# A vision-transformer layer on one core: attention scores in 64-row halves, LayerNorm by 128 tokens, the router for seven of nine token tiles ahead of the last two, the token table on VectorE, and the biases b2 and sb2 as a contracted row

## The chip, the cores and the metric

The kernel runs on one core of a Trainium2 chip. The metric is the device time of one execution in microseconds (us). Time before: 248.84 us, the median of three runs (248.74 to 249.63).

## What is computed

32 images are cut into 36 patches each (1152 tokens of 768 inputs) and embedded into D = 256. Attention has 16 heads of 16 columns, works within each image, is causal, and has a sigmoid in place of a softmax. Queries, keys and values are the tokens times signs. A LayerNorm follows, then a mixture of 8 experts (hidden size 352, 2 experts for each token) beside one shared expert, and a second LayerNorm. Cut to what matters:

```
h = patches @ W.T + b
Q, K, V = h * sign(bv_q), h * sign(bv_k), h * sign(bv_v)        # 16 heads x 16
attn = where(causal, sigmoid(Q K^T * SCALE * 4), 0);  h1 = layernorm(h + attn V)
scores = softmax(h1 @ gate_w.T); idx = top_2(scores + gate_b); rw = scores at idx
expert(x) = silu((x @ w1 + b1) * (x @ w3 + b3)) @ w2 + b2
out = layernorm(h1 + sum_k rw_k * expert_k(h1) + shared_expert(h1))
```

## The kernel before

All work is written out by hand for each engine, with semaphores between the engines; each engine executes its own list in order. There are five stages.

**Embedding.** The tokens come in four chunks of 8 images (288 tokens). ScalarE rounds a chunk's patches to `patch_hi`, and VectorE (`rest_of_chunk`) and, for the second half of chunks 2 and 3, GpSimd (L483) subtract to get `patch_lo`. TensorE multiplies high and low parts (`embed`, L1066). ScalarE keeps the result in `hT` (`keep_hT`). VectorE and GpSimd then begin on the query operands.

**Attention.** NA = 16 tiles of two images (TT = 72 tokens). The head of a query is selected by a mask over the 128 partitions: `qx[c]` holds the embedding's half c times the sign, once for each of its 8 heads, with zeros outside the head. VectorE builds c = 0 (`queries`, L761, one instruction for each tile) and GpSimd c = 1 (`second_queries`, L474). On TensorE a tile is, in this order: `scores` (for each c a causal mask L1102 and the products L1106, for two images), `to_tokens` (L1114), `z_transpose` of the tile before (L1137), `attend` (L1127), `h1_transpose` of an earlier tile (L1144) and, where a tile of 128 tokens is complete, `logits` (L1154). ScalarE makes `sigmoid` of the scores (L574) and copies `h1T`. VectorE does `values` (L771), `residual` (L781) and the LayerNorm's `statistics`, `moments` and `normalise` for 72 tokens at a time; GpSimd makes the inverse deviation (L455, L458).

**Routing.** VectorE takes the logits of NT = 9 tiles of 128 tokens to a softmax, to ranks (`compare`, `select`), to slots (`find_slots`), and to the one-hot tables `at_pos` (`positions`) and `ids`; the products with part numbers in `ids` are made by GpSimd (L524 to L529). TensorE's `prefix` counts ahead of `find_slots`, and `slot_tokens` (L1266) multiplies the two tables into the list of token numbers `idx`. GpSimd gathers rows by it. Meanwhile TensorE computes the shared expert in UF = 7 units (`shared_up`, L1226) and five tiles of `shared_down` (L1247). A unit i writes one of two pairs of PSUM banks, so `shared_up(i)` waits for VectorE's `shared_gate(i - 2)`; `shared_down(0)` waits for the silu of units 0 to 2 on ScalarE.

**Experts.** R = 25 tiles of 128 routed rows pass through `x_transpose`, `up` (L1180), `hid_transpose` (L1189) and `down` (L1200). **Tail:** the sum of three parts for each token, the second LayerNorm and the store.

Before the routing, the 16 tiles of 72 normalised rows are stored to DRAM and loaded back as `resid` in tiles of 128 rows; GpSimd adds the bias sb2 to them (L500). b2 is added by VectorE in `keep_y`.

## Time and profile before

| | |
|---|---|
| median of three runs | 248.84 us |
| the profiled execution: its own time | 249.97 us |
| its span in the trace | 248.2 us |
| busy: TensorE, VectorE, ScalarE, GpSimd | 92%, 55%, 38%, 45% |
| mean granted TensorE clock | 0.979 |

The span runs from the first to the last instruction that the trace shows. Busy shares are means over stages with different limits, so they say little by themselves. Clocks are shares of 2.4 GHz: 1.00 is 2.4 GHz and 0.50 is 1.2 GHz, the two levels that occur. Rows of the timeline merge instructions of one kind: start, duration, engine, line, operation, output<-input, count, and in brackets the idle time ahead of them with what ended it.

### The profile page before, as it was taken

How to read it: one execution, taken by the hardware profiler on the slowest of the kernel's cores; microseconds unless marked ns; L12 is line 12 of the kernel's file. 1: busy time of each engine (PE TensorE's matmuls, PEld its weight loads, DVE VectorE, ACT ScalarE, POOL GpSimd, SP SyncE). 2: the span in 40 equal slices, each digit the busy share in tenths (PEclk: the TensorE clock that was granted, in tenths of full speed). 3: DMA queues.
4: the chain of work that ended last, by engine and by line, in shares of the span. 5: the costliest groups of instructions: out<-in, count | busy, mean ns of one | idle time of the engine just before them, and what ended most of it. 6: DMA issues, size and time to landing. Idle time of an engine off the chain costs nothing.

```text
span 248.2 us, 5651 instructions
## 1 busy us (share of the span) xinstructions
PE 228.6 (92%) x1673; PEld 166.4 (67%) x1674; DVE 137.7 (55%) x327; ACT 95.2 (38%) x210; POOL 112.6 (45%) x149
## 2 busy tenths in 40 slices
PE   6989989999999989499999999999999999999880
PEld 6878845666666655267677777777777777776770
DVE  2599167777776599933534453535353544433491
ACT  4654545555553541103346242424233333331023
POOL 8439038777672145731334444445353534133042
PEclk9999999999999999959999999999999999999997
DMA  6899999700010399001011212221212222011735
GB/s 195 272 363 314 322 325 325 232 25 26 26 28 26 88 340 409 33 23 35 30 45 63 63 63 63 63 63 63 63 63 63 63 56 71 21 42 42 250 136 190
DMA packets 22497, 30.96 MB, mean 125 GB/s; under 512 B 2992, under 2 KB 18832, under 8 KB 22352
## 3 DMA queue, kind: packets, MB, share of 16 engines
q1 hardware_dynamic: 20080, 24.17, 30.6%
q0 software_dynamic: 2400, 6.56, 8.6%
q8 instruction: 11, 0.18, 0.3%
q14 instruction: 6, 0.05, 0.1%
HBM read 25.09 MB, written 5.64 MB: 124 GB/s over the span
## 4 chain that ended last, share of the span: by engine, by line
PE 46%; DVE 1%; ACT 1%; issue 1%; POOL 1%; POOLq 0%
PE ps_lo L1180 22%; PE ps_hi L1200 13%; PE ps_hi L1189 3%; PE ps_lo L1226 2%; PE ps_hi L1167 2%; PE ps_lo L1348 1%; PE ps_hi L1247 1%; PE ps_hi L1348 1%; PE ps_hi L1343 0%; DVE hT_acc L1025 0%; DVE stats L1032 0%; POOL rstd L545 0%; ACT gath L681 0%; DVE work L901 0%; ACT work L624 0%
## 5 line engine op out<-in xcount | busy, mean ns | idle before, releaser
L1180 PE MATMUL ps_lo<-w,xT 128*128 x200 | 63.2, 459 | 0.3 <-ACT xT L653 0.3
L1180 PEld LDWEIGHTS ps_lo<-w,xT 128*128 128x128 f32 x200 | 37.7, 189 | 18.0 <-issue 0.6
L516 POOL DMA_INDIRECT y_rows<-yb,dest x25 | 24.7, 987 | 44.0 <-DVE yb L889 44.0
L873 DVE TENSOR_TENSOR work<-ps_lo,scratch 128x352 f32<-128x352 f32 x50 | 23.9, 520 | 32.6 <-PE ps_lo L1180 32.6
L508 POOL DMA_INDIRECT gath<-h_rows,idx x25 | 24.4, 975 | 29.5 <-PE ps_hi L1167 21.2
L1200 PE MATMUL ps_hi<-w2s,hidT 128*128 x150 | 36.6, 380 | 0.0
L1200 PEld LDWEIGHTS ps_hi<-w2s,hidT 128*128 128x128 f32 x150 | 26.7, 191 | 2.6
L1226 PE MATMUL ps_lo<-h1T,w 128*128 128x384 f32 (+1 forms) x72 | 27.3, 526 | 0.6 <-DVE work L901 0.6
L653 ACT ACTIVATE xT<-ps_hi 128x256 f32<-128x256 f32 x25 | 9.6, 382 | 46.2 <-PE ps_hi L1167 46.2
L574 ACT ACTIVATE scratch<-ps_lo 36x576 f32<-36x576 f32 x32 | 20.6, 645 | 16.4 <-PE ps_lo L1106 15.9
L474 POOL TENSOR_TENSOR scratch<-hT_acc,sel_qk 128x576 f32<-128x576 f32 x16 | 20.1, 1261 | 13.6 <-DVE sel_qk L753 7.8
L889 DVE TENSOR_TENSOR yb<-ps_hi,scratch 128x256 f32<-128x256 f32 x25 | 10.6, 425 | 27.2 <-PE ps_hi L1200 26.5
L1226 PEld LDWEIGHTS ps_lo<-h1T,w 128*128 128x128 f32 (+1 forms) x72 | 13.6, 197 | 10.0 <-issue 5.0
L1106 PE MATMUL ps_lo<-scratch,hT_acc 128*36 128x288 f32 x128 | 20.2, 406 | 0.0
L659 ACT ACTIVATE work<-work 128x352 f32<-128x352 f32 x25 | 12.4, 497 | 19.1 <-DVE work L881 19.1
L761 DVE TENSOR_TENSOR scratch<-hT_acc,sel_qk 128x576 f32<-128x576 f32 x16 | 16.3, 1016 | 0.6
L1247 PE MATMUL ps_hi<-w2s,gath 128*128 128x256 f32 (+1 forms) x54 | 12.9, 384 | 2.5 <-DVE hT_acc L908 1.5
L881 DVE TENSOR_TENSOR work<-work 128x352 f32<-128x352 f32 x25 | 13.1, 525 | 3.3 <-DVE work L873 1.9
L1247 PEld LDWEIGHTS ps_hi<-w2s,gath 128*128 128x128 f32 (+1 forms) x54 | 10.0, 190 | 5.8 <-issue 2.5
L458 POOL TENSOR_TENSOR rstd<-var_eps,half_neg 72x1 f32<-72x1 f32 x16 | 12.6, 785 | 1.2
L1189 PE MATMUL ps_hi<-ident,work 128*128 128x128 f32 (+1 forms) x75 | 12.3, 273 | 0.0
L796 DVE TENSOR_SCALAR htok<-ps_hi,mv,rstd 72x256 f32 (+1 forms) x16 | 8.6, 538 | 6.3 <-POOL rstd L458 6.3
(173 smaller groups left out, 367.6 us busy)
## 6 DMA issues: line engine op xcount, KB each, us to landing
...
```

The costliest lines, as they stand in the source:

```text
L474: nc.gpsimd.tensor_tensor(*query_operands(t, u, 1), ALU.mult).then_inc(q1_ready, 1)
L508: nc.gpsimd.indirect_dma_start(out=xg[:, r % 2, :], out_offset=None, in_=h1_dram, in_offset=bass.IndirectOffsetOnAxis(ap=idx[:, r:r + 1], ...
L516: nc.gpsimd.indirect_dma_start(out=y_dram, out_offset=bass.IndirectOffsetOnAxis(ap=dest[:, r:r + 1], axis=0), in_=yb[:, r % 2, :], in_offs ...
L574: nc.scalar.activation(att[u][keys, :, queries].rearrange("p (c h) q -> p c h q", c=C), ps_lo[keys, C * u:C * (u + 1), 0:HPC * IMG].rearra ...
L761: v.tensor_tensor(*query_operands(t, u, 0), ALU.mult).then_inc(q_ready, 1)
L873: v.tensor_tensor(dst, ps_lo[:, u * 2 + i, 0:HID], b13[:, bass.ds(e * H2 + i * HID, HID)], ALU.add).then_inc(done, 1)
L1106: last = mm(banks[i], hT[:, c, at:at + IMG], qx[t % 2][:, c, :, i * IMG:(i + 1) * IMG], start=False, stop=True)
L1180: last = mm(ps_lo[:, u * 2 + i, 0:HID], xT[:, u, c * P:(c + 1) * P], w13[:, c, bass.ds(e * H2 + i * HID, HID)], start=(c == 0), stop=(c == ...
L1189: last = nc.tensor.transpose(ps_hi[0:m, 1, j * P:(j + 1) * P], hid[:, u, s:s + m], ident[:, :])
L1200: last = mm(routed_y_bank(r), hidT[0:m, u, j, :], w2s[0:m, j, bass.ds(e * D, D)], start=(j == 0), stop=(j == NHC - 1))
L1226: last = mm(ps_lo[0:rows, 2 * u + j, 0:GT], w13[:, c, at:at + rows], h1T[:, c, g * GT:(g + 1) * GT], start=(c == 0), stop=(c == C - 1))
L1247: last = mm(y_bank(t), hsT[0:m, g % 2, j, x:x + P], w2s[0:m, j, SH * D:(SH + 1) * D], start=(j == 0), stop=(j == NHC - 1))
```

## The change

- **Scores.** The 128 partitions are two halves of 64, and each half has its own 4 heads (HPP = 4) in the query operand. A tile's scores are now 4 mask products (two halves, two images) and 8 products of 64 rows and 144 columns, in place of 4 and 4 of 128 rows and 288 columns; the two halves write different PSUM banks. The query operand is built for a chunk of 8 images at once: on VectorE as four `tensor_scalar` of 288 columns, on GpSimd as one `tensor_tensor` of 1152. `scores(0)` moves from ahead of the last chunk's embedding to behind it.
- **LayerNorm.** `residual` writes a full-width transposed tensor, and `z_transpose`, the statistics, `normalise`, `h1_transpose` and `keep_h1T` work on 9 tiles of 128 tokens in place of 16 of 72. The normalised rows stay in `resid`, so that the reload and GpSimd's L500 are gone.
- **Routing.** The router's steps run for seven tiles first and for the last two behind them; `prefix` counts in two parts. GpSimd's products for `ids` go to VectorE, the number of free slots comes from integer arithmetic, and `positions` is 18 instructions of 128 columns in place of 2 of 1152.
- **Biases.** b2 and sb2 are row 97 of the last part of w2, against a row of ones; `keep_y` becomes a copy.

```diff
+        LAST_OF = [-(-P * (n + 1) // TT) - 1 for n in range(NT)]
+
+        def norm_tile(t):
+            return LAST_OF.index(t) if t in LAST_OF else None
...
+            def second_queries(n):
                 pool.wait_ge(sel_ready_qk, 1)
...
-            second_queries(0, 0)
+                pool.wait_ge(hT_ready, C * (n + 1))
+                if n >= 2:
+                    pool.wait_ge(scores_done, CT * (n - 1))
+                nc.gpsimd.tensor_tensor(*query_operands(n, 1, 0, HPP), ALU.mult).then_inc(q1_ready, 1)
 
...
-                                        ALU.add).then_inc(resid_ready, 1)
+                second_queries(n - POOL_FROM)
+            pool.wait_ge(embed_done, C * len(CHUNKS))
+            pool.wait_ge(q1_ready, 2)
+            link(nc.gpsimd.memset(hidT[TAIL:TAIL + 1, :, NHC - 1, :], 1.0))
+            nc.gpsimd.memset(hsT[TAIL:TAIL + 1, :, NHC - 1, :], 1.0).then_inc(ones_ready, 1)
+            pool.wait_ge(ones_ready, 1)
+            for n in range(NT):
+                k = (LAST_OF[n] + 1) // CT + 1
+                if 2 <= k < len(CHUNKS) and (n == 0 or (LAST_OF[n - 1] + 1) // CT + 1 < k):
+                    second_queries(k)
+                inverse_deviation(n)
...
-            nc.gpsimd.memset(ids[:, 0:NT, 2 * R:3 * R], 0.0)
-            pool.wait_ge(in_tile_ready, 1)
-            nc.gpsimd.tensor_tensor(ids[:, :, 0:R], in_tile,
-                                    part_f[:, :].unsqueeze(1).broadcast_to([P, TOP * NT, R]), ALU.mult)
-            for k in range(TOP):
-                nc.gpsimd.tensor_tensor(ids[:, k * NT:(k + 1) * NT, R:2 * R], in_tile[:, k * NT:(k + 1) * NT, :],
-                                        iota_f[:, 0:NT].unsqueeze(2).broadcast_to([P, NT, R]), ALU.mult)
-            nc.gpsimd.tensor_copy(ids[:, NT:2 * NT, 2 * R:3 * R], in_tile[:, NT:2 * NT, :]).then_inc(ids_ready, 1)
-            pool.wait_ge(h1_stored, 16 * NA)
...
+            def queries(n, a, b):
+                if n >= 2:
+                    dve.wait_ge(scores_done, CT * (n - 1))
+                out, x, _ = query_operands(n, 0, a, b)
+                for i in range(b - a):
+                    v.tensor_scalar(out[:, i, :, :], x[:, i, :, :], sel_qk[:, 0, a + i:a + i + 1], None,
+                                    ALU.mult).then_inc(q_ready, 1)
...
+            def tile(t):
+                last = t + 1 == NA
+                n = norm_tile(t - 1)
+                if n is not None:
+                    statistics(n)
+                if t + 1 < NA:
+                    values(t + 1)
+                if n is not None:
+                    moments(n)
+                n = norm_tile(t - 2)
+                if n is not None:
+                    normalise(n)
+                k, step = t // CT + 1, t % CT
+                if 2 <= k < len(CHUNKS) and step < 2:
+                    queries(k, step * HPP // 2, (step + 1) * HPP // 2)
+                residual(t)
+                if last:
+                    normalise(NT - 2)
...
             dve.wait_ge(hT_ready, C)
-            queries(0, 0)
+            queries(0, 0, HPP)
             rest_of_chunk(3)
-            queries(1, 1)
+            dve.wait_ge(hT_ready, C * 2)
+            queries(1, 0, HPP)
             dve.wait_ge(hT_ready, C * len(CHUNKS))
-            values(0, 0, P)
...
-                v.tensor_tensor(yb[:, u, :], routed_y_bank(r), b2b[:, bass.ds(e * D, D)],
-                                ALU.add).then_inc(y_ready, 1)
+                v.tensor_copy(yb[:, u, :], routed_y_bank(r)).then_inc(y_ready, 1)
...
+                v.tensor_copy(lo_f[:, :], slot_lo[:, :])
+                link(v.tensor_tensor(in_tile, iota_row[:, 0:R].unsqueeze(1).broadcast_to([P, TOP * NT, R]),
+                                     slot_hi[:, :].unsqueeze(2).broadcast_to([P, TOP * NT, R]), ALU.is_equal))
+                v.tensor_scalar(ids[:, :, 0:R], in_tile, part_f[:, :], None, ALU.mult)
+                v.tensor_tensor(ids[:, :, R:2 * R], in_tile, code_b[:, :].unsqueeze(2).broadcast_to([P, TOP * NT, R]),
+                                ALU.mult).then_inc(ids_ready, 1)
...
             def positions(k):
-                last = v.tensor_tensor(at_pos[:, k * NT:(k + 1) * NT, :],
-                                       iota_b[:, :].unsqueeze(1).broadcast_to([P, NT, P]),
-                                       lo_b[:, k * NT:(k + 1) * NT].unsqueeze(2).broadcast_to([P, NT, P]),
-                                       ALU.is_equal)
-                if k == TOP - 1:
-                    last.then_inc(at_pos_ready, 1)
+                for i in range(k * NT, (k + 1) * NT):
+                    last = v.tensor_scalar(at_pos[:, i, :], iota_b[:, :], lo_f[:, i:i + 1], None, ALU.is_equal)
...
+            shift(0, 0, EARLY)
+            moments(NT - 1)
+            softmax(0, 0, EARLY)
+            normalise(NT - 1)
             dve.wait_ge(sbias_loaded, 16)
             shared_gate(0)
-            normalise(NA - 1, 1)
+            select(0, EARLY)
+            weigh(0, EARLY)
+            shift(1, EARLY, NT)
+            softmax(1, EARLY, NT)
+            select(EARLY, NT)
+            weigh(EARLY, NT)
             shared_gate(1)
-            softmax()
-            compare()
+            find_slots()
+            positions(0)
+            positions(1)
             shared_gate(2)
-            select()
+            keep_shared(0)
             shared_gate(3)
-            find_slots()
-            keep_shared(0)
+            find_tokens()
+            find_experts()
+            keep_shared(1)
             shared_gate(4)
-            positions(0)
-            keep_shared(1)
-            positions(1)
+            find_rows()
             shared_gate(5)
             keep_shared(2)
-            find_experts()
-            find_tokens()
...
+            def scores(t):
+                u, n = t % 2, t // CT
                 if t >= 2:
                     pe.wait_ge(sig_done, TI * (t - 1))
+                pe.wait_ge(q_ready, HPP * (n + 1))
+                pe.wait_ge(q1_ready, n + 1)
+                rows = [slice(p * PR, (p + 1) * PR) for p in range(PAIRS)]
+                keys = [slice(i * PL, i * PL + IMG) for i in range(TI)]
+                for p in range(PAIRS):
+                    for i in range(TI):
+                        mm(ps_lo[keys[i], PAIRS * u + p, 0:C * HPP * IMG].rearrange("k (x q) -> k x q", q=IMG),
+                           ident_bf[rows[p], p * PR:p * PR + IMG],
+                           mask_bf[rows[p], :].unsqueeze(1).broadcast_to([PR, C * HPP, IMG]), start=True, stop=False)
                 for c in range(C):
-
-                    pe.wait_ge((q_ready, q1_ready)[c], t + 1)
-                    banks = [ps_lo[i * PL:i * PL + IMG, C * (t % 2) + c, 0:HPC * IMG].rearrange(
-                        "p (h q) -> p h q", h=HPC) for i in range(TI)]
-                    for i in range(TI):
-                        mm(banks[i], ident_bf[:, 0:IMG], mask_bf[:, :].unsqueeze(1).broadcast_to([P, HPC, IMG]),
-                           start=True, stop=False)
-                    for i in range(TI):
-                        at = (t * TI + i) * PL
-                        last = mm(banks[i], hT[:, c, at:at + IMG], qx[t % 2][:, c, :, i * IMG:(i + 1) * IMG],
-                                  start=False, stop=True)
-                    last.then_inc(scores_done, 1)
-
-            def to_tokens(t, rows):
+                    for p in range(PAIRS):
+                        for i in range(TI):
+                            at, q = (t * TI + i) * PL, (t % CT * TI + i) * IMG
+                            last = mm(ps_lo[keys[i], PAIRS * u + p, c * HPP * IMG:(c + 1) * HPP * IMG].rearrange(
+                                          "k (a q) -> k a q", a=HPP),
+                                      hT[rows[p], c, at:at + IMG], qx[n % 2][rows[p], c, :, q:q + IMG],
+                                      start=False, stop=(c == C - 1))
+                last.then_inc(scores_done, 1)
...
-                pe.wait_ge(at_pos_ready, 1)
                 pe.wait_ge(ids_ready, 1)
                 for i in range(TOP * NT):
-                    last = mm(ps_hi[:, 2, 0:4 * R], at_pos[:, i, :], ids[:, i, :], start=(i == 0),
+                    if i % NT == 0:
+                        pe.wait_ge(at_pos_ready, i // NT + 1)
+                    last = mm(ps_hi[:, 2, 0:3 * R], at_pos[:, i, :], ids[:, i, :], start=(i == 0),
                               stop=(i == TOP * NT - 1))
                 last.then_inc(index_done, 1)
...
             for t in range(NA):
-                if t >= 3:
-                    h1_transpose(t - 3, TT)
+                n = norm_tile(t - 3)
+                if n is not None:
+                    h1_transpose(n)
                 if t + 1 < NA:
-                    if t >= 1:
-                        scores(t + 1, rows[t + 1])
-                    if t >= 3:
-                        pe.wait_ge(v_ready, t + 1)
-                        logits(t - 3)
-                    to_tokens(t + 1, rows[t + 1])
+                    scores(t + 1)
+                    to_tokens(t + 1)
                 else:
-                    pe.wait_ge(weights_loaded, 16 * 4 * NE)
+                    pe.wait_ge(weights_loaded, 16 * (4 * NE + 2))
                     shared_up(0, [0])
-                if t >= 1:
-                    z_transpose(t - 1, (t - 1) % 2, TT)
-                attend(t, t % 2, rows[t])
-            h1_transpose(NA - 3, TT)
+                n = norm_tile(t - 1)
+                if n is not None:
+                    z_transpose(n)
+                attend(t)
+                n = norm_tile(t - 4)
+                if n is not None and t + 1 < NA:
+                    pe.wait_ge(v_ready, t + 2)
+                    logits(n)
...
+            h1_transpose(NT - 2)
             pe.wait_ge(v_ready, NA)
-            logits(NA - 4)
-            h1_transpose(NA - 2, TT)
-            logits(NA - 3)
-            shared_up(1)
-            h1_transpose(NA - 1, TT)
-            logits(NA - 2)
-            logits(NA - 1)
+            for n in range(LOGITS, NT - 1):
+                logits(n)
+            shared_up(1, [0])
+            h1_transpose(NT - 1)
+            shared_up(1, [1])
+            logits(NT - 1)
             shared_up(2)
+            prefix()
             shared_up(3)
             shared_down(0)
-            prefix()
             shared_up(4)
+            slot_tokens()
             shared_down(1)
             shared_up(5)
             shared_down(2)
-            slot_tokens()
             for i in range(6, UF):
                 shared_up(i)
```

Three places in the lists of instructions follow. First VectorE at the end of the embedding, before and after (L753 and L751 make the signs, L722 and L718 are `rest_of_chunk`, L761 is `queries`):

```order
L753 TENSOR_SCALAR sel_qk<-own_head,sgn_qk 128x8 x2
L722 TENSOR_TENSOR first_lo<-gath,first_hi 128x3x288
L761 TENSOR_TENSOR scratch<-hT_acc,sel_qk 128x576
L722 TENSOR_TENSOR patch_lo<-gath,patch_hi 128x864
L761 TENSOR_TENSOR scratch<-hT_acc,sel_qk 128x576
```

```order
L751 TENSOR_SCALAR sel_qk<-own_head,sgn_qk 128x4 x2
L718 TENSOR_TENSOR first_lo<-gath,first_hi 128x3x288
L761 TENSOR_SCALAR scratch<-hT_acc,sel_qk 128x288 x4
L718 TENSOR_TENSOR patch_lo<-gath,patch_hi 128x864
L761 TENSOR_SCALAR scratch<-hT_acc,sel_qk 128x288 x4
```

Four instructions of `queries` now stand where one stood, ahead of the rest of chunk 3. GpSimd in the same place, before and after (L474 and L484 are `second_queries`, L483 and L491 its part of chunks 2 and 3):

```order
L474 TENSOR_TENSOR scratch<-hT_acc,sel_qk 128x576
L483 TENSOR_TENSOR first_lo<-gath,first_hi 128x3x288
L474 TENSOR_TENSOR scratch<-hT_acc,sel_qk 128x576
L483 TENSOR_TENSOR patch_lo<-gath,patch_hi 128x864
L474 TENSOR_TENSOR scratch<-hT_acc,sel_qk 128x576
```

```order
L469 MEMSET scratch 128x1152
L491 TENSOR_TENSOR first_lo<-gath,first_hi 128x3x288
L484 TENSOR_TENSOR scratch<-hT_acc,sel_qk 128x1152
L491 TENSOR_TENSOR patch_lo<-gath,patch_hi 128x864
L484 TENSOR_TENSOR scratch<-hT_acc,sel_qk 128x1152
```

The first `second_queries` moves behind chunk 2, and each is twice as long. Second, TensorE over one attention tile with everything in it, before and after:

```order
L1144 MATMUL ps_hi<-ident,htok 128x72 x2
L1102 MATMUL ps_lo<-mask_bf,ident_bf 36x288 x2
L1106 MATMUL ps_lo<-scratch,hT_acc 36x288 x2
L1102 MATMUL ps_lo<-mask_bf,ident_bf 36x288 x2
L1106 MATMUL ps_lo<-scratch,hT_acc 36x288 x2
L1154 MATMUL ps_hi<-gwT,h1T 128x8 x2
L1114 MATMUL ps_hi<-ident,hT_acc 128x128 x2
L1137 MATMUL ps_hi<-ident,scratch 72x128 x2
L1127 MATMUL ps_hi<-scratch 32x72 x16
```

```order
L1152 MATMUL ps_hi<-ident,resid 128x128 x2
L1103 MATMUL ps_lo<-mask_bf,ident_bf 36x288 x4
L1110 MATMUL ps_lo<-scratch,hT_acc 36x144 x8
L1120 MATMUL ps_hi<-ident,hT_acc 128x128 x2
L1145 MATMUL ps_hi<-ident,h1T 128x128 x2
L1135 MATMUL ps_hi<-scratch 32x72 x16
```

Scores become one group of masks and one of products; the transposes (L1152, L1145) come in 9 of the 16 tiles. Third, TensorE in the routing (L1226 and L1232 are `shared_up`, L1247 and L1255 `shared_down`, L1266 and L1285 `slot_tokens`), before from `prefix` on, and after:

```order
L1257 MATMUL ps_hi<-sel,ones_bf 128x8
L1226 MATMUL ps_lo<-h1T,w 128x384 x4
L1247 MATMUL ps_hi<-w2s,gath 128x256 x3
L1226 MATMUL ps_lo<-h1T,w 96x384 x4
L1247 MATMUL ps_hi<-w2s,gath 128x256 x3
L1266 MATMUL ps_hi<-gath 128x100 x18
L1226 MATMUL ps_lo<-h1T,w 128x384 x4
L1247 MATMUL ps_hi<-w2s,gath 128x256 x6
```

```order
L1265 MATMUL ps_hi<-sel,ones_bf 128x8
L1232 MATMUL ps_lo<-h1T,w 128x384 x4
L1255 MATMUL ps_hi<-w2s,gath 128x256 x3
L1232 MATMUL ps_lo<-h1T,w 128x384 x4
L1285 MATMUL ps_hi<-gath 128x75 x18
L1255 MATMUL ps_hi<-w2s,gath 128x256 x3
L1232 MATMUL ps_lo<-h1T,w 96x384 x4
L1255 MATMUL ps_hi<-w2s,gath 128x256 x3
```

`prefix` now stands ahead of unit 3 and the first `shared_down`, which stood ahead of it, and `slot_tokens` ahead of the second and third `shared_down` and unit 5, which stood ahead of it.

## Rows read from the trace of the kernel before

**Rows 1.** Stages: busy time of each engine, granted clock (PEclk), DMA share.

```profile
32.97:77.90 44.93, 44.48 (x762) 27.95 (x761) 33.66 (x101) 21.82 (x41) 28.99 (x41) 1.00 0.42 124
78.53:114.72 36.19, 30.37 (x137) 19.60 (x132) 25.89 (x61) 10.87 (x20) 13.99 (x14) 0.91 0.46 159
105.84:111.66 5.82, 5.82 (x25) 3.94 (x26) 1.75 (x8) 0.18 (x1) 2.17 (x2) 0.50 0.09 25
```

**Rows 2.** Timeline of TensorE, one attention tile.

```profile
69.72 0.34 PE L1144 MATMUL ps_hi<-ident,htok 72*128 72x72 f32 x2
69.99 0.30 PE L1102 MATMUL ps_lo<-mask_bf,ident_bf 128*36 128x288 bf16 x2
70.13 0.65 PE L1106 MATMUL ps_lo<-scratch,hT_acc 128*36 128x288 f32 x4
70.61 0.29 PE L1102 MATMUL ps_lo<-mask_bf,ident_bf 128*36 128x288 bf16 x2
...
71.32 0.61 PE L1154 MATMUL ps_hi<-gwT,h1T 128*128 128x8 f32 x4
71.78 0.41 PE L1114 MATMUL ps_hi<-ident,hT_acc 128*128 128x128 f32 x2
72.03 0.38 PE L1137 MATMUL ps_hi<-ident,scratch 128*72 128x128 f32 x2
72.35 0.71 PE L1127 MATMUL ps_hi<-scratch 128*32 128x72 f32 x32
72.98 0.34 PE L1144 MATMUL ps_hi<-ident,htok 72*128 72x72 f32 x2
```

**Rows 3.** Chain that ended last, expert tiles: start, us, what.

```profile
127.33 2.37 PE ps_lo L1180 x8
...
131.54 2.37 PE ps_lo L1180 x8
```

**Rows 4.** Timeline of TensorE, last chunk's embedding and first `attend`.

```profile
25.21 0.40 PE L1066 MATMUL ps_hi<-patch_hi,first_lo 128*128 128x288 f32 x1
...
30.16 0.30 PE L1102 MATMUL ps_lo<-mask_bf,ident_bf 128*36 128x288 bf16 x2
...
32.97 0.71 PE L1127 MATMUL ps_hi<-scratch 128*32 128x72 f32 x32
```

**Rows 5.** Timeline of VectorE and GpSimd in chunk 2, then GpSimd in attention.

```profile
17.07 1.74 DVE L722 TENSOR_TENSOR first_lo<-gath,first_hi 128x864 fp32r<-128x864 f32 x1 [0.41 <-ACT first_hi L595]
...
17.88 2.83 POOL L483 TENSOR_TENSOR first_lo<-gath,first_hi 128x864 fp32r<-128x864 f32 x1
18.73 2.60 DVE L761 TENSOR_TENSOR scratch<-hT_acc,sel_qk 128x576 f32<-128x576 f32 x1
...
47.38 1.14 POOL L474 TENSOR_TENSOR scratch<-hT_acc,sel_qk 128x576 f32<-128x576 f32 x1
```

**Rows 6.** Timeline of GpSimd's L500, then of VectorE's routing steps.

```profile
90.48 5.55 POOL L500 TENSOR_TENSOR htok<-htok,scratch 128x768 f32<-128x768 f32 x3 [8.42 <-DMA htok<-h_rows]
...
86.51 0.23 DVE L842 TENSOR_TENSOR probs<-lex,lrec 128x72 f32<-128x72 f32 x1
...
90.08 0.76 DVE L857 TENSOR_TENSOR gath<-gath 128x576 f32<-128x576 f32 x1
...
91.66 0.90 DVE L859 TENSOR_SCALAR sel<-rank 128x72 bf16<-128x72 f32 x1
92.48 3.84 DVE L861 TENSOR_SCALAR hot<-rank 128x72 f32<-128x72 f32 x2
```

**Rows 7.** Timeline of ScalarE at the first sigmoid.

```profile
25.38 1.28 ACT L574 ACT_TABLE_LOAD   x1 [0.88 <-PE ps_lo L1106]
26.67 1.32 ACT L574 ACTIVATE scratch<-ps_lo 36x576 f32<-36x576 f32 x2
```

**Rows 8.** Timeline of TensorE in the routing.

```profile
84.91 5.38 PE L1226 MATMUL ps_lo<-h1T,w 128*96 128x384 f32 x16
...
105.84 1.66 PE L1266 MATMUL ps_hi<-gath 128*128 128x100 bf16 x18 [2.77 <-POOL gath L529]
```

444 lines of the change are left out of this document (206 added, 238 removed).

## The prediction

> **What bounds the kernel now.** I read the stages first, then TensorE's timeline in each, and last what each engine does while TensorE stands still. In attention TensorE is busy for 44.5 of 44.9 us [rows 1]: one tile follows the other with no gap, and a tile costs what its groups cost in sequence [rows 2]. The expert tiles are as dense: one starts 4.21 us after the other [rows 3], 25 times, and no part of the change shortens them. Between them lies the routing, from the end of the last `attend` (78.53) to the first `x_transpose` (114.72): 36.2 us, in which TensorE is busy 30.4 [rows 1] and stands still 5.8, most of it for VectorE's tables and GpSimd's products for `ids` (2.8 us [rows 8]). There the clock falls to half for 5.8 us while TensorE is busy [rows 1], which costs another 2.9. So the bound is TensorE's own work, except in the routing, where it is VectorE's chain.
>
> **Expert tiles and tail: 0.** w2 with 97 rows in place of 96 has as many columns to stream, and `keep_y`, as a copy from PSUM, lies where VectorE waits for TensorE anyway. b2b, sb2 and the reload of 1152 KB are off the queue; the two loads of b1 and b3 are needed only by the first expert tile. If the cover were gone, `keep_y` would have 4.21 us for each tile.
>
> **Attention: -10.9.** The scores of a tile cost 1.33 us (69.99 to 71.32), two groups of a mask and of products for two images, 0.62 and 0.71 [rows 2]. Eight instructions of 352 columns take 2.37 us, 0.296 each [rows 3], so one of 288 columns takes 0.242 alone, and four in sequence 0.97; but the four of L1106 start 0.48 before the next mask [rows 2]. The two images write different partitions and overlap by two. `attend` shows the same more weakly: 32 instructions of 72 columns would be 1.94 in sequence and take 0.63, an overlap of 3.1 [rows 2]. The new form asks for an overlap of four, of which two are halves of the rows, and no row of this trace has those. Bounds: with it, a tile's scores cost one group, 0.71; without it, 1.33 as before. I take 0.71, since both rows of split work overlap nearly fully. The Trainium skill, TensorEngine Tiling (Array Packing), Key Properties, says that tiles operate independently and that 64x64 gives four of them; this stands by itself, since no row shows it for rows.
>
> Between the starts of attend(0) and attend(15) TensorE will issue 15 `attend` of 0.63, 14 `scores` of 0.71, 14 `to_tokens` of 0.28, 8 `z_transpose` of 0.32, 7 `h1_transpose` of 0.27, 6 `logits` of 0.46 and half a unit of 1.3 (a unit is 2.6 to 2.7, half of 5.38 [rows 8]): 9.5 + 9.9 + 3.9 + 2.6 + 1.9 + 2.8 + 1.3 = 31.9. A tile is then 2.1 on average, so others come into view. ScalarE needs 1.31 for two sigmoids [rows 7] and is covered. VectorE is the next late one: `h1_transpose` waits for `normalise`, which stands behind `values`, about 1.0 after `to_tokens`, where `attend` ends 0.63 after it; four times no `logits` lies between (0.4 each), and two `logits` wait for `values` behind `statistics` (0.2 each). That is 2.1. 34.0 in place of 44.9.
>
> **Start: +5.5.** By its count of instructions this edit costs VectorE less than before; its place is what costs, and it is the term I trust least. In chunk 2 VectorE's L722 began at 17.07 and took 1.74, GpSimd's L483 began at 17.88 and took 2.83, to 20.71, and VectorE's L761 began at 18.73 and took 2.60, to 21.33, just 0.62 after GpSimd's end [rows 5]. They took turns: each waited for the whole instruction of the other. A `tensor_scalar` does so as well: while GpSimd ran three L500 from 90.48 to 96.03 (1.85 each), L859 ended 0.2 after the first, and the two L861 of 72 columns took 3.84 together, one for each of the other two [rows 6]. The four new `queries` stand ahead of the rest of chunk 3, and GpSimd has four instructions queued there. So: L718 ends at 18.05; GpSimd chunk 2, 1.9 (18.81 to 20.71 was its own part [rows 5]), to 19.95; first query 20.2; `second_queries(0)` of 1152 columns, 2.1 (twice 1.14 less one start [rows 5]), 22.3; query 22.5; GpSimd chunk 3, 24.4; query 24.65; `second_queries(1)` 26.75; last query 26.95; rest of chunk 3, 27.9. The chunk's embedding begins at 27.95 and not 25.21: +2.7 [rows 4].
>
> The row has a `tensor_scalar` with plain columns, the new one reads 8 pieces of 36. The Trainium skill, VectorE: DVE Perf Modes, "Mode 2x_2P", says that such an instruction takes both ports if the outermost dimensions are even, which 8 is, and SBUF — State Buffer, "Who interferes with whom", that the pair it shares with GpSimd is locked for the whole instruction. By that the form changes nothing; the trace agrees for the plain form, and no row has the other.
>
> TensorE stands still from 23.3 to 27.95. Before, a stretch of 2.8 us without work (after a thin one) ended at half clock and 5.82 us of work ran at it [rows 1, 8]. Here up to 2.9 would be lost, nothing at the other end; I take 2.2. Then 4.95 of embedding, `scores` 0.7, and now the table load of 1.28 and the sigmoids of 1.31 come behind it, where before the load lay under the embedding [rows 4, 7]: attend(0) 3.4 after the embedding, not 2.8, +0.6. Together 2.7 + 2.2 + 0.6 = 5.5.
>
> **Routing: +2.6.** Counted from the end of attend(15). A linked step on 72 columns starts every 0.26, one on 576 every 0.79 [rows 6], so one on 448 costs 0.65. The softmax of seven tiles waits for the exponents at 4.6 (behind a table load of 1.28), and `normalise` of the last tile stands behind it: 6.2. TensorE has nothing from 4.1 on: 2.1 idle. `shared_gate(0)`, five steps of 0.65, `weigh`, and some 15 small steps for the last two tiles: the second selection is ready at 13.9, TensorE idle from 11.0: 2.9. Unit 3 waits for `shared_gate(1)`, which stands behind `weigh`, at 15.0: 0.9. Then `find_slots` (3.5) and 18 `positions` (0.11 each, 2.0) lie ahead of `shared_gate(2)`; unit 2's silu is ready at 21.6, and `shared_down(0)`, next on TensorE after unit 3 (to 17.6), waits for it: 4.0. Idle 9.9 against 5.8, +4.1. What the early start, the freed GpSimd (4 us of waiting at L859 and L861, 2.8 at `ids`) give is inside these times: it goes to a wait for the shared expert's gates. The clock: 2.9 was lost before; it may fall again at 11 to 15, and be back before the dense part, or at 17.6, so 0 to 2.9; I take 1.5, -1.4.
>
> **Sum.** 5.5 - 10.9 + 2.6 = -2.8 on the profiled execution's 249.97 (span 248.2 and 1.8 around it), which lay 1.1 over the median of 248.84: **246.0**.
>
> **Rivals.** (A) The `queries` don't take turns with GpSimd, because of the pieces. For: no row has the form. Against: all plain forms wait. The embedding of chunk 3 then begins at 23.3 (-4.7), without a cold clock (-2.2): 239.1. (B) The clock stays up at the start and in the routing (-2.2 - 1.5): 242.3. Against it speaks that less idle time sufficed before [rows 1, 8]. (C) The halves of the rows don't overlap, and the kernel is slower: 14 `scores` cost 0.62 more, 8.7, of which the 2.1 of waits for VectorE and some start slack are absorbed, +6.9: 252.9. It decides above about 1.16 us for a tile's scores, where 250.1 is passed. For it: no row of this kind. Against: both other splits overlap.
>
> **How the numbers follow.** Likeliest, as summed: 0.50, own range 243 to 249.5 (clock terms 0 to 2.9, attention's waits 0 to 4). A 0.20, B 0.15, C 0.08, others 0.07. The range 237.5 to 250.5 leaves out C and the edges of A. This kernel's runs tell a change from none at about 0.5%, 1.2 us: faster than 247.6 are A, B, 0.33 of the 0.50 and 0.02 of the others, 0.70; same are 0.11 and 0.03, 0.14; slower 0.06, 0.02 and C, 0.16.
>
> **What would show it.** L761 in the first `queries` lasting about 2 us each, beside GpSimd's; the last chunk's first L1066 near 28; the tile's scores at 0.7; attend(0) to attend(15) at 34; an idle stretch of some 4 us ahead of the first `shared_down`, ended by a silu; the same 4.21 for an expert tile. It is wrong if the first L1066 of chunk 3 starts at 23 to 24, if scores cost over 1.1, or if the time from the last `attend` to the first `x_transpose` is under 36.

## The result and the profile after

The changed kernel takes **252.74 us** (median of 6 runs, 249.99 to 253.75), the kernel before 249.00 in the runs beside it (248.44 to 249.63): 1.0117 times as long, 95% interval 1.0083 to 1.0151. It is slower, by a little over 1%. The ratios in this document leave out runs that took over 1.5% longer than the fastest of the same kernel (here 253.75), so they differ a little from the quotients of the medians. I had forecast 246.0, with a range of 237.5 to 250.5. The profiled execution took 253.06 (span 251.3); against the 249.97 of before (span 248.2) that is +3.1, where my sum gave -2.8.

The stages of the new kernel, as in [rows 1] (stretch, length, busy time and instructions of PE, PEld, DVE, ACT and POOL, granted clock, DMA share, GB/s): attend(0) to attend(15), then the end of attend(15) to the first `x_transpose`.

```profile
37.16:76.29 39.13, 35.60 (x847) 25.34 (x847) 18.61 (x72) 21.94 (x37) 9.58 (x16) 0.96 0.28 89
76.93:117.78 40.85, 32.18 (x135) 20.47 (x131) 24.94 (x95) 11.19 (x20) 3.70 (x6) 0.87 0.25 84
```

attend(0) starts 4.2 later (37.16 for 32.97), attention is 5.8 shorter (39.13 for 44.93), the routing 4.7 longer (40.85 for 36.19). What follows the first `x_transpose` takes 133.5 in both (251.3 - 117.78 and 248.2 - 114.72). 4.2 - 5.8 + 4.7 = 3.1, the whole difference. The waits of TensorE between 14 and 125 us (line, who ended the wait, total, times, longest) show where it stood still; I call such a stretch a stand:

```profile
PE ps_hi L1066 <- DVE patch_lo L718: 4.4, 1, 4.4
PE ps_hi L1255 <- ACT gath L623: 3.3, 1, 3.3
PE ps_hi L1274 <- DVE sel L858: 2.7, 1, 2.7
PE ps_hi L1135 <- issue: 2.5, 1, 2.5
PE ps_hi L1152 <- DVE resid L795: 2.0, 2, 1.6
PE ps_hi L1135 <- ACT scratch L570: 1.4, 1, 1.4
PE ps_lo L1232 <- DVE work L900: 0.9, 1, 0.9
```

All but one of these I had written down. That one is 2.50 us in the middle of attend(2), for which no engine released anything. The timeline of TensorE there (start, duration, operation, idle time before it):

```profile
40.84 0.45 PE L1135 MATMUL ps_hi<-scratch 128*32 128x72 f32 x15
43.80 0.47 PE L1135 MATMUL ps_hi<-scratch 128*32 128x72 f32 x17 [2.50 <-issue]
44.20 0.36 PE L1103 MATMUL ps_lo<-mask_bf,ident_bf 64*36 64x288 bf16 x4
44.35 1.18 PE L1110 MATMUL ps_lo<-scratch,hT_acc 64*36 64x144 f32 x16
...
46.08 1.19 PE L1135 MATMUL ps_hi<-scratch 128*32 128x72 f32 x32
```

An `attend` has 32 matmuls and its waits stand ahead of the first. It breaks off after 15, and soon after it goes on, the scores and the next `attend` run at half clock (1.18 and 1.19, elsewhere 0.66 and 0.71).

### The profile page after: what moved, and what is told of

Same layout as the page of the kernel before. It is cut to its first block and busy times, and to the rows that moved or that the text cites. A ratio compares the mean times of both kernels' runs of the same rounds, so it can differ in the third digit from the quotient of the medians.

```text
span 251.3 us, 5419 instructions
## 1 busy us (share of the span) xinstructions
PE 222.1 (88%) x1775; PEld 166.4 (66%) x1776; DVE 124.5 (50%) x341; ACT 94.5 (38%) x204; POOL 82.5 (33%) x118
## 5 line engine op out<-in xcount | busy, mean ns | idle before, releaser
L1232 PE MATMUL ps_lo<-h1T,w 128*128 128x384 f32 (+1 forms) x72 | 28.7, 542 | 0.9 <-DVE work L900 0.9
L1232 PEld LDWEIGHTS ps_lo<-h1T,w 128*128 128x128 f32 (+1 forms) x72 | 14.2, 203 | 10.5 <-issue 6.2
L1255 PE MATMUL ps_hi<-w2s,gath 128*128 128x256 f32 (+1 forms) x54 | 14.4, 415 | 4.7 <-ACT gath L623 4.4
L1255 PEld LDWEIGHTS ps_hi<-w2s,gath 128*128 128x128 f32 (+1 forms) x54 | 10.7, 205 | 7.9 <-ACT gath L623 5.5
L1135 PE MATMUL ps_hi<-scratch 128*32 128x72 f32 x512 | 12.0, 235 | 3.9 <-issue 2.5
L889 DVE COPY yb<-ps_hi 128x256 f32<-128x256 f32 x25 | 10.6, 425 | 8.2 <-PE ps_hi L1206 8.2
L773 DVE TENSOR_TENSOR scratch<-ps_hi,scratch 128x128 f32<-128x128 f32 x32 | 7.7, 281 | 13.3 <-PE ps_hi L1120 13.3
L1135 PEld LDWEIGHTS ps_hi<-scratch 128*32 128x32 f32 x512 | 9.0, 113 | 7.0 <-issue 5.5
L473 POOL TENSOR_TENSOR var_eps<-mv,eps 128x1 f32<-128x1 f32 x9 | 1.8, 198 | 34.5 <-DVE mv L791 34.5
L761 DVE TENSOR_SCALAR scratch<-hT_acc,sel_qk 128x288 f32<-128x288 f32 x16 | 12.2, 812 | 0.0
```

The source lines that it names most:

```text
L1135: last = mm(ps_hi[32 * g:32 * g + 32, 0, c * TT:(c + 1) * TT], vt[u][:, h * 32:(h + 1) * 32], att[u][:, (p * C + c) * HPP + a, :], start=( ...
L1232: last = mm(ps_lo[0:rows, 2 * u + j, 0:GT], w13[:, c, at:at + rows], h1T[:, c, g * GT:(g + 1) * GT], start=(c == 0), stop=(c == C - 1))
L1255: last = mm(y_bank(t), hsT[0:m, g % 2, j, x:x + P], w2s[0:m, j, SH * D:(SH + 1) * D], start=(j == 0), stop=(j == NHC - 1))
```

## The experiments

Beside each other, the time of every kernel, its ratio to the kernel before with the interval, and from its profiled execution attend(0), attention (attend(0) to attend(15)) and routing (end of attend(15) to the first `x_transpose`), in us:

| kernel | median | ratio | attend(0) | attention | routing |
|---|---|---|---|---|---|
| before | 249.0 | 1 | 32.97 | 44.93 | 36.19 |
| changed | 252.74 | 1.0117 (1.0083 to 1.0151) | 37.16 | 39.13 | 40.85 |
| a_again | 252.6 | 1.0123 (1.0077 to 1.0169) | 38.85 | 38.10 | 39.60 |
| e1_rest_first | 248.4 | 0.9972 (0.9943 to 1.0001) | 30.96 | 40.40 | 39.60 |
| e2_loads_late | 249.3 | 1.0019 (0.9994 to 1.0044) | 37.19 | 35.39 | 40.75 |
| e3_gate2 | 246.6 | 0.9823 (0.9762 to 0.9884) | 37.09 | 39.52 | 35.66 |
| e4_route | 247.1 | 0.9923 (0.9895 to 0.9950) | 38.10 | 35.63 | 34.75 |
| e5_cover | 247.4 | 0.9951 (0.9926 to 0.9977) | 35.83 | 35.97 | 39.61 |
| e6_quiet | 243.2 | 0.9765 (0.9744 to 0.9785) | 31.36 | 37.17 | 39.61 |
| e7_combo | 238.0 | 0.9562 (0.9536 to 0.9588) | 30.74 | 36.63 | 33.07 |
| e8_one | 249.4 | 1.0013 (0.9988 to 1.0037) | 32.33 | 41.24 | 41.03 |
| e9_spread | 236.2 | 0.9491 (0.9451 to 0.9531) | 30.92 | 35.38 | 33.06 |
| e10_tables | 234.9 | 0.9428 (0.9388 to 0.9469) | 29.88 | 35.37 | 33.23 |
| e11_load_back | 240.5 | 0.9651 (0.9605 to 0.9697) | 29.87 | 42.79 | 31.74 |

### Is the stand in attend(2) always there? (a_again)

> The changed kernel once more, without an edit, for a second profiled execution and more times. In the first, TensorE stood still for 2.50 us in the middle of attend(2) (L1135, 41.30 to 43.80) with nothing released by any engine, while the weights' loads filled the DMA engines, and ran at half clock for 3.4 us soon after; and the times lay in two groups, 250.0 to 250.6 with a span of 248.2 and 252.5 to 253.1 with spans of 250.7 to 251.3. Theory I: the stand is in every execution and is a wait for TensorE's own instructions, which are fetched by the same DMA engines; then a stand of 2 to 3 us without a releaser is there again in attention, whatever the time. Theory II: it comes in some executions only and makes the two groups; then a profile of the 250 us group has none, and one of the 252.7 us group has it. Expected time 250 to 253.5.

The stand is there again, 2.50 us after the same 15 matmuls, at 42.98 instead of 41.30. One of its six runs took 249.55, the others 252.5 and more; so the two groups are there again too, and this profile is of the upper one; theories I and II are not told apart by it. Behind this stand the clock stays at its full level, and attention takes 38.10, 1.0 less than in the first execution.

### The rest of the last chunk ahead of the queries (e1_rest_first)

```
             rest_of_chunk(2)
+            rest_of_chunk(3)
             dve.wait_ge(hT_ready, C)
             queries(0, 0, HPP)
-            rest_of_chunk(3)
             dve.wait_ge(hT_ready, C * 2)
             queries(1, 0, HPP)
```

> VectorE makes the rest of the last chunk ahead of the four instructions of queries(0) instead of behind them; all else is as in the changed kernel. Theory (the queue of queries taking turns with GpSimd delays the last chunk's embedding): the first L1066 of the last chunk begins 2 to 3.5 us earlier than 27.04, the half clock of 27 to 31 is shorter or gone, attend(0) begins at 33.5 to 35 instead of 37.16, and the time falls by 2.5 to 4 us. Rival (the start is bound elsewhere, by the queries ahead of scores(0) or by the patches' arrival): the embedding moves, scores(0) does not, and the time falls by less than 1 us.

First the same place in the changed kernel, which answers to [rows 4, 5]: VectorE, then GpSimd and TensorE (start, duration, operation):

```profile
17.44 8.48 DVE L761 TENSOR_SCALAR scratch<-hT_acc,sel_qk 128x288 f32<-128x288 f32 x4
25.84 1.05 DVE L718 TENSOR_TENSOR patch_lo<-gath,patch_hi 128x864 fp32r<-128x864 f32 x1
...
17.29 2.15 POOL L491 TENSOR_TENSOR first_lo<-gath,first_hi 128x864 fp32r<-128x864 f32 x1 [7.53 <-ACT first_hi L592]
19.39 2.18 POOL L484 TENSOR_TENSOR scratch<-hT_acc,sel_qk 128x1152 f32<-128x1152 f32 x1
21.53 2.09 POOL L491 TENSOR_TENSOR patch_lo<-gath,patch_hi 128x864 fp32r<-128x864 f32 x1
23.59 2.17 POOL L484 TENSOR_TENSOR scratch<-hT_acc,sel_qk 128x1152 f32<-128x1152 f32 x1
...
30.59 0.34 PE L1066 MATMUL ps_hi<-patch_hi,first_lo 128*128 128x288 f32 x1
```

Four queries take 8.48 us beside four instructions of GpSimd, one turn each; when GpSimd is done (25.76), the rest of the chunk takes 1.05 and the next four queries 1.20 together. The last row is the first product at nearly full clock: the chunk began at 27.04 and ran at half clock until then. In e1 VectorE's row at that place is

```profile
19.09 1.20 DVE L718 TENSOR_TENSOR patch_lo<-gath,patch_hi 128x864 fp32r<-128x864 f32 x1 [1.63 <-ACT patch_hi L592]
20.22 8.53 DVE L761 TENSOR_SCALAR scratch<-hT_acc,sel_qk 128x288 f32<-128x288 f32 x8
```

while TensorE goes from one chunk to the next without a stand or a cold product (one at half clock): attend(0) starts at 30.96, 6.2 earlier than in the first execution, where I expected 2.2 to 3.7. The queries still take turns, but nobody waits. The median falls by 4.2; the profiled execution, at 246.86, is one of the fastest. Attention took 1.3 longer and now has two stands, 2.61 in attend(2) and 0.88 two tiles later: the first came with the same instruction, 6.2 us earlier in time.

### Weights' loads late (e2_loads_late)

```
+                if e == 6:
+                    sp.wait_ge(av_done, 10)
```

ahead of an expert's loads on SP.

> The loads of the last two experts' weights wait until the tenth attend is done, so that the DMA engines have little to move from about 37 to 63 us; all else is as in the changed kernel. Theory (the stand of 2.50 us in attend(2) is an instruction fetch held up behind the weights' loads): no stand at 41 to 44, no half clock after it, attend(0) to attend(15) takes 34 to 36.5 us instead of 39.1, the time falls by 2.5 to 4 us, unless the loads hold up another fetch at 63 to 70. Rival (the stand has nothing to do with the loads): it stays at the same instruction, and the time stays within 0.5 us.

Nothing stands in attend(2) any more, the clock is full through attention, and attention takes

```profile
37.19:72.58 35.39, 33.97 (x847) 24.52 (x847) 18.41 (x72) 21.94 (x37) 9.59 (x16) 1.00 0.33 105
```

3.7 less, as expected; the time falls by 3.3. The start and the routing are those of the changed kernel.

### VectorE's and TensorE's order in the routing (e3_gate2, e4_route)

e3 moves one line:

```
             shared_gate(1)
+            shared_gate(2)
             find_slots()
             positions(0)
             positions(1)
-            shared_gate(2)
```

> VectorE does shared_gate(2) ahead of find_slots; TensorE's order is that of the changed kernel. Theory (the stand of 3.35 or 2.40 us ahead of shared_down(0) is the wait for unit 2's silu behind VectorE's tables): that stand is gone, those of 2.7 and 0.9 stay, the tables come 0.6 us later, TensorE is at half clock for less time, and the time falls by 2.5 to 4.5 us, to 248 to 250. Rival (slot_tokens then waits for the tables in its place): the stand moves to slot_tokens, and the time falls by less than 1.5 us.

The stand ahead of `shared_down(0)` is gone and none took its place; the routing falls by 5.2 to 35.66, of which 3.35 are the stand and 1.8 the clock (TensorE busy for 30.3 instead of 32.2 with the same work). The median falls by some 6, more than I expected. Its six times lie far apart (242.81, and 246.27 to 248.17), and the ratio rests on the lowest two; all six lie below the fastest run of the changed kernel (249.55), so that the edit gains is sure, and how much is not. The profiled one, 248.17, has a stand of 2.78 in attend(2).

e4 moves `shared_gate(1)` right behind `select(0, EARLY)` besides, and on TensorE

```
+                shared_up(3)
                 pe.wait_ge(sel_ready, 2)
...
             prefix()
-            shared_up(3)
-            shared_down(0)
             shared_up(4)
+            shared_down(0)
             slot_tokens()
```

> In the routing VectorE does shared_gate(1) right behind the first selection and shared_gate(2) ahead of find_slots, and TensorE does unit 3 between the two parts of the prefix and unit 4 ahead of shared_down(0); all else is as in the changed kernel. Theory (TensorE's stands of 2.71, 0.89 and 3.35 us wait for gates that stand behind tables on VectorE, and the half clock of 92 to 104 follows from them): the stands between 87 and 100 sum to 1 to 2.5 us instead of 6.95, the half clock is shorter or gone, the stretch from attend(15) to the first x_transpose falls from 40.85 to 31 to 35 us, and the time falls by 5 to 9 us. Rival (the table for the gathers is late instead, since the gates stand ahead of it): x_transpose(0) waits for its gather, and the time falls by less than 3 us.

TensorE's timeline in the routing, of the changed kernel and then of e4 (the rows of before are [rows 8]):

```profile
90.76 0.18 PE L1274 MATMUL ps_hi<-sel,before 128*128 128x16 bf16 x1 [2.71 <-DVE sel L858]
...
91.89 4.54 PE L1232 MATMUL ps_lo<-h1T,w 128*128 128x384 f32 x8 [0.89 <-DVE work L900]
99.78 2.93 PE L1255 MATMUL ps_hi<-w2s,gath 128*128 128x256 f32 x6 [3.35 <-ACT gath L623]
```

```profile
88.73 0.18 PE L1275 MATMUL ps_hi<-sel,before 128*128 128x16 bf16 x1 [0.56 <-DVE sel L858]
...
89.85 2.85 PE L1232 MATMUL ps_lo<-h1T,w 128*128 128x384 f32 x8 [0.89 <-DVE work L900]
92.53 1.46 PE L1255 MATMUL ps_hi<-w2s,gath 128*128 128x256 f32 x6
95.29 0.49 PE L1286 MATMUL ps_hi<-gath 128*128 128x75 bf16 x9 [1.30 <-DVE gath L949]
96.67 0.50 PE L1286 MATMUL ps_hi<-gath 128*128 128x75 bf16 x9 [0.89 <-DVE gath L949]
```

A unit that took 4.54 takes 2.85, a `shared_down` 1.46 for 2.93. The sum of the stands between 87 and 100 falls from 6.95 to 3.6, not to 1 to 2.5: two turned up ahead of `slot_tokens`, which now comes before its tables are ready. The rival thus holds in part, within TensorE's order, but `x_transpose(0)` does not wait for its gather. The routing falls by 6.1, the time by 5.5. This execution has no stand in attend(2), though the loads ran; more on that below.

### Cover for the clock (e5_cover)

```
             for n in range(1, len(CHUNKS)):
+                if n == 3:
+                    for _ in range(30):
+                        mm(ps_lo[:, 0, 0:D], w_hi[:, 0, 0:P], w_hi[:, 0, 0:D], start=True, stop=True)
                 embed(n)
```

> TensorE gets 30 products of 256 columns, whose result nobody reads, ahead of the last chunk's embedding, where it stands for 4.4 us in the changed kernel; all else is as there. 48 products of that embedding took 6.5 us in one execution of the changed kernel (27.04 to 33.50) and 7.6 in another (27.48 to 35.1), of which 3.4 or 6.8 us at half clock; at the full clock they take 6.3 to 6.5 at 0.131 each. Theory (the half clock follows from the stand): with the cover the last chunk begins within 0.3 us of 27.04 to 27.48 and all of it runs at the full clock, attend(0) begins at 36.0 to 36.8 and the time falls by 1 to 2.6 us. The 60 instructions more in TensorE's stream move the places where its instructions run out: the stand in the middle of attend(2) comes some 60 instructions earlier (in the scores or the attend just ahead), or not at all. Rival (the cover costs as much as the clock gives): within 0.5 us.

TensorE's timeline from the cover to the first scores:

```profile
22.67 3.76 PE L1294 MATMUL ps_lo<-first_hi 128*128 128x256 f32 x30
27.23 0.37 PE L1066 MATMUL ps_hi<-patch_hi,first_lo 128*128 128x288 f32 x1 [0.80 <-DVE patch_lo L718]
...
32.16 0.30 PE L1103 MATMUL ps_lo<-mask_bf,ident_bf 64*36 64x288 bf16 x4
```

The chunk begins 0.2 later and takes 4.93, at the full clock, where it took 6.46 in the first execution of the changed kernel and 7.7 in a_again. That much of the clock is shown to be the price of the stand ahead of it: 1.5 to 2.8 us. The time falls by 5.2, where I expected 1 to 2.6: attention is 3.2 shorter (35.97), since there is no stand of 2.5, and the routing 1.2. A packet of 16 KB on the DMA queue that carries instructions came at 34.6, ahead of attend(0), with the loads running; it may be early because 60 more instructions had gone by, which no run tests by itself. What such a packet has to do with the stand follows below, under "The packet and the stand".

### Start, loads and routing together (e6_quiet, e7_combo, e9_spread, e10_tables)

e6 is e1 with the wait of e2 put ahead of expert 3 for `av_done` 8, e7 is e6 with e4's order, and e9 is e7 with the wait at 14 and a semaphore of their own for the shared expert's weights. e10 adds two activations of one element:

```
+            nc.scalar.activation(touched[:, 0:1], eps[:, :], ACT.Sigmoid)
             keep_hT(len(CHUNKS) - 1)
...
+            nc.scalar.activation(touched[:, 1:2], eps[:, :], ACT.Exp)
             act.wait_ge(sbias_loaded, 16)
```

> As e1_rest_first (the rest of the last chunk ahead of the queries), and the loads of the weights of experts 3 to 7 wait until the eighth attend is done, so that the DMA engines are idle when attention begins, and full from its eighth tile on. In e1_rest_first TensorE stood still for 2.61 and 0.88 us in attention without a releaser. Theory (it waits for its own instructions, which lie behind the weights' loads in the DMA engines): both stands are gone, attend(0) stays at about 31, attend(0) to attend(15) takes 35 to 36.5 us instead of 40.4, and the time is 243 to 245.5 us, 3 to 5 below that of e1_rest_first, unless a later fetch is held up by the late loads. Rival (the stands come from TensorE starting attention early): they stay, and the time is 247.5 to 249.5.

> All three edits together: the rest of the last chunk first, the weights of experts 3 to 7 late, and the routing's order of e4_route. If their gains add up (4.2 for the first, 3.4 for the second, 5.6 for the third against the changed kernel's 252.6 us) the time is 239 to 240.5 us. Rival (they share the same half-clock stretches or a wait goes to the next one, the gather's table or the shared weights): 242 to 245 us.

> As e7_combo, but the shared expert's weights have a semaphore of their own, so that the routing's first unit waits for them alone, and the weights of experts 3 to 7 wait until the fourteenth attend is done instead of the eighth: nearly all of attention then runs beside idle DMA engines. In e7_combo TensorE stood for 0.71 us in the thirteenth attend without a releaser, and a tile late in attention took 0.3 us longer. Theory (these are instructions that come late behind the loads, and the routing's long products need few instructions): both are gone, attend(0) to attend(15) takes 35.4 to 35.7 us, and the time is 1 us less than that of e7_combo, 236.5 to 237.5. Rival (the late loads hold up the routing, its stores or its gathers): 238 to 240.

> As e9_spread, with two activations of one element whose result nobody reads: a sigmoid ahead of the last chunk's copies and an exponential right behind the last sigmoid, so that ScalarE's two table loads of 1.28 us lie in its idle time. Theory (both loads stand on the path, one ahead of attend(0), the other ahead of the first softmax and so ahead of the last normalise): the stand of 1.3 us ahead of attend(0) and 1.3 of the 1.6 us ahead of the last h1_transpose go, and the time is 2 to 2.6 us less than that of e9_spread. Rival (copies between need a table of their own, or another wait takes the place): less than 1 us.

e6: the stand in attend(2) is gone, 243.2 us. Two stands without a releaser came beside the late loads, 0.63 ahead of a `z_transpose` and 0.72 in attend(12). e7: 238.0, below the 239 to 240.5 that the sum of the gains gave; with all three no cold stretch is left ahead of the tail (granted clock 0.996). It still has a stand of 0.71 in attend(12). e9: that stand is gone too, attention 35.38, 236.2 us. e10: the 1.3 ahead of attend(0) and 1.3 of the 1.6 ahead of the last `h1_transpose` are gone, but the time falls by 1.4 and not by 2 to 2.6: its routing is no shorter (33.23, 33.06 in e9), since TensorE is busy for 29.2 in it instead of 27.7, with the clock at 0.95 instead of 1.00. **e10, at 0.943 of the time of the kernel before, is the fastest version**; it beats the changed kernel by 18 us with the same tiling. e11, whose TensorE has the same program, shows the price of that cold stretch: its routing takes 31.74 at the full clock, 1.5 less.

### One turn in place of four (e8_one)

```
-                for i in range(b - a):
-                    v.tensor_scalar(out[:, i, :, :], x[:, i, :, :], sel_qk[:, 0, a + i:a + i + 1], None,
-                                    ALU.mult).then_inc(q_ready, 1)
+                v.tensor_tensor(*query_operands(n, 0, a, b), ALU.mult).then_inc(q_ready, b - a)
```

> VectorE's queries of a chunk are one tensor_tensor of 1152 columns instead of four tensor_scalars of 288; place and order stay those of the changed kernel. There the four of queries(0) took 8.48 us beside GpSimd's instructions of 2.1 each (17.44 to 25.92), one turn behind GpSimd for each. Theory (it is the number of turns that costs, not the columns): the one instruction ends at 20 to 21.5, L718 of the last chunk begins 3.5 to 5.5 us earlier than 25.84, the last chunk's embedding 2.5 to 4.5 us earlier than 27.04, and the time falls by 2 to 6 us (the clock's share is open). Rival (a tensor_tensor of 1152 columns holds VectorE as long as four turns do): no change of more than 1 us.

VectorE's timeline in place of the 8.48 us:

```profile
17.49 3.23 DVE L759 TENSOR_TENSOR scratch<-hT_acc,sel_qk 128x1152 f32<-128x1152 f32 x1
20.64 2.96 DVE L718 TENSOR_TENSOR patch_lo<-gath,patch_hi 128x864 fp32r<-128x864 f32 x1
```

GpSimd's four now start at 17.34, 19.45, 22.64 and 25.48, and every row of the two engines is its wait for the other's whole instruction and then its own work. The query waits until 19.5 and needs 1.2. The chunk begins at 23.74 and attend(0) at 32.33, 4.8 earlier. The time falls by 3.2 only, since attention has stands of 2.50 and 0.51 and more half clock (41.24). The Trainium skill, SBUF — State Buffer, "Who interferes with whom", says that the pair of ports that VectorE and GpSimd share is an exclusive lock, and that a VectorE instruction with two SBUF inputs contends with a GpSimd instruction that reads SBUF; these rows agree.

### The loads back (e11_load_back)

```
-                if e == 3:
-                    sp.wait_ge(av_done, 14)
```

> As e10_tables, with the wait ahead of the weights of experts 3 to 7 taken away again, so that attention begins beside full DMA engines as in the changed kernel; TensorE's program is the same as in e10_tables. In the executions profiled so far, an instruction packet of 16 KB began 3.9 to 4.1 us after attend(0) in five of six with the loads running, each with a stand of 2.5 to 2.8 us after 15 matmuls of attend(2), and 0.9 to 1.2 us after it in the sixth and in the four with idle DMA engines, without a stand. Theory (the loads make the packet late, and the late packet makes the stand): a packet about 4.0 us after attend(0), a stand of 2.5 to 2.8 us at the same place, attend(0) to attend(15) 38 to 40.5 us, and a time 2.5 to 5 us above that of e10_tables, 237.5 to 240. Rival (the packet's time depends on TensorE's own program and start, not on the loads): packet at about 1 us, no stand, and 234.5 to 236.

The attention stage and the routing, then TensorE's timeline at the two stands:

```profile
29.87:72.66 42.79, 37.41 (x847) 26.64 (x847) 19.23 (x74) 23.31 (x39) 9.57 (x16) 0.92 0.48 147
73.30:105.04 31.74, 27.70 (x135) 17.98 (x131) 24.76 (x95) 9.66 (x19) 3.68 (x6) 1.00 0.32 109
```

```profile
33.55 0.45 PE L1141 MATMUL ps_hi<-scratch 128*32 128x72 f32 x15
35.13 0.47 PE L1141 MATMUL ps_hi<-scratch 128*32 128x72 f32 x17 [1.13 <-issue]
...
42.99 0.32 PE L1141 MATMUL ps_hi<-scratch 128*32 128x72 f32 x3 [2.89 <-issue]
44.33 1.19 PE L1141 MATMUL ps_hi<-scratch 128*32 128x72 f32 x32
```

One wait on SP's queue taken away costs 5.6 us (234.9 to 240.5): the stand is back behind the same 15 matmuls, smaller than I expected (1.13 for 2.5 to 2.8), with one of 2.89 behind it and half clock from 44.3 to about 51. The packet came 2.5 us after attend(0) and not 4.0, attention took 42.79 where I had at most 40.5, and the time lies 0.5 above my range: the direction is as the theory says, the sizes are not.

**The packet and the stand.** The row of the queue that carries instructions, in a half microsecond around the packet's start, in the changed kernel (41.0 to 41.5) and in e10 (30.9 to 31.4; packets, MB, share of the 16 engines):

```profile
q1 hardware_dynamic: 134, 0.16, 104.1%
q8 instruction: 1, 0.02, 13.9%
```

```profile
q8 instruction: 1, 0.02, 15.5%
q1 hardware_dynamic: 12, 0.01, 6.0%
```

| execution | loads | packet after attend(0) starts | stand | resumes after the packet |
|---|---|---|---|---|
| changed | running | 4.0 | 2.50 | 2.6 |
| a_again | running | 4.1 | 2.50 | 2.5 |
| e1, e3, e8 | running | 4.0 to 4.1 | 2.61, 2.78, 2.50 | 2.6 to 2.8 |
| e11 | running | 2.5 | 1.13 | 2.7 |
| e4 | running | 1.1 | none | |
| e5 | running | 1.2 ahead of it | none | |
| e2, e6, e7, e9, e10 | held back (e2's running out) | 0.9 to 1.3 | none | |

TensorE has done the 15th matmul of attend(2) 4.1 us after attend(0) started. Where packet plus 2.7 lies before 4.1 there is no stand in attend(2), and else there is one: all thirteen executions fit. The other stands without a releaser (the second ones of e1, e8 and e11, and those of e6 and e7 in late attention) fit as well: all twelve in these traces end 2.4 to 2.8 us after a packet of this queue began. And in e1, e8 and e11 the same number of instructions lies between the first stand and the second, 126 matmuls and 126 weight loads (semaphore waits not counted); in e11:

```profile
35.12:42.98 7.86, 4.58 (x126) 3.17 (x126) 2.90 (x11) 2.96 (x5) 3.31 (x4) 1.00 1.09 323
```

That is what one would see if each packet brought TensorE about that many instructions and it stood when the next was late. In the kernel before the packet began 4.2 after attend(0) (37.2) beside full DMA engines and nothing stood. It used its instructions more slowly, 762 matmuls in 44.93 us [rows 1], where the new form has 847 in 39.13, or in 35.4 without a stand; that this is why nothing stood there is likely but not shown.

## Why the prediction was wrong

**Start, +5.5; measured +4.2 and, in a_again, +5.9.** The mechanism was right: four `queries` take turns with GpSimd, 8.48 us, the chunk's embedding begins at 27.04 (I had 27.95, of which 0.6 is data that came earlier in this execution: chunk 2's L718 began at 16.46, L722 before at 17.07 [rows 5]). The clock cost 1.5 and 2.8 (2.2 taken); attend(0) 3.66 after the embedding (3.4 taken). e1 and e5 show both parts. Rival A is excluded.

**Scores, 0.71 a tile; measured 0.73.** The halves of the rows overlap fully. This is the row of one tile, which answers to [rows 2]:

```profile
52.42 0.30 PE L1103 MATMUL ps_lo<-mask_bf,ident_bf 64*36 64x288 bf16 x4
52.56 0.66 PE L1110 MATMUL ps_lo<-scratch,hT_acc 64*36 64x144 f32 x16
53.15 0.44 PE L1120 MATMUL ps_hi<-ident,hT_acc 128*128 128x128 f32 x2
53.42 0.38 PE L1145 MATMUL ps_hi<-ident,h1T 128*128 128x128 f32 x2
53.74 0.71 PE L1135 MATMUL ps_hi<-scratch 128*32 128x72 f32 x32
```

Rival C is excluded as a mechanism; that its time (252.9) is what came is coincidence.

**Attention, 34.0; measured 39.1. This is the step that failed.** I summed TensorE's groups and VectorE's waits and put at nothing any stand that no engine ends: 2.50 us behind the 15th matmul of attend(2), beside the weights' loads. The sum itself was 1.4 short: without a stand the stretch takes 35.4 (e2, e9, e10), with TensorE busy for 34.0 of it where I had 31.9; a tile with only scores and `to_tokens` takes 1.73 (30.92 to 32.65 in e9) and not 1.62, while the waits were 1.4 in place of 2.1. The other 3.7 are the 2.50 of the stand and about 1.2 of half clock behind it (0.2 in a_again); e2 removes both by moving loads alone, and e11 brings stands and half clock back. This term alone takes the forecast from 246.0 to 251.1, out of the range. The gain of the change in attention is thus 9.5 without a stand, near the 10.9 forecast.

**Routing, +2.6; measured +4.7.** The idle terms were right in place and nearly in size: 1.59, 2.71, 0.89 and 3.35 (I had 2.1, 2.9, 0.9 and 4.0), each ended by the engine that I named; all idle time grew by 2.9 (8.7 for 5.8), less than the 4.1 forecast. The second failed term is the clock. I took 1.5 of a range up to 2.9, a gain of 1.4 over before. TensorE was busy for 32.2 where the same work takes 27.7 at the full clock (e9): 4.5, outside my range and 3.0 above my value. The error was to bound the loss by what one stand had cost before; here there were three near one another. The unit between them took 4.54, and behind the last the clock is at its half level, 1.2 GHz:

```profile
99.80:103.00 3.20, 3.20 (x7) 2.47 (x8) 0.26 (x1) 0.39 (x1) 0.00 (x0) 0.50 0.00 0
```

**Expert tiles, 0; measured 0.** In the new kernel's chain that ended last, the rows that answer to [rows 3] again lie 4.21 apart, and the stage with the tail takes the same 133.5.

```profile
143.05 2.37 PE ps_lo L1186 x8
...
147.26 2.37 PE ps_lo L1186 x8
```

**The sum.** (The two parts of my routing term, 4.1 and -1.4, make 2.7 and not 2.6.) Start -1.3, attention +5.1, routing +2.1 against my terms: 5.9, about the distance from 247.1 (the forecast for the profiled execution) to 253.06. Rival B (the clock stays up) did not come either: the clock lost more than I took. Half of the 0.16 that I gave to "slower" sat on C, which is not what happened, and the rest on small misses of the sum; none of it stood for a stand like this one.

**Open.** Why e4's packet came at 1.1 beside running loads was not settled: running loads go with a late packet in six of eight executions, and idle engines with an early one in all. Nor whether the runs of 249.6 to 250.6 of the changed kernel are those without a stand: the distance of 2 to 3 us would fit, and no profile fell on one. That the packet on that queue holds TensorE's instructions is inferred from the agreement of times, from the equal count of instructions between two stands, and from the stand's vanishing with the loads; the trace does not name its reader. Why e10 has a cold stretch in the routing that e9, with longer stands, and e11, with the same ones, do not have is open too, and so is why the clock fell behind the stand of 2.50 in the first execution and not in a_again.
